# Expert tiles: the place of the next rows' normalisation and copy among the squares

**Profile.** How to read it: one execution, slowest core, us unless ns; L and a number is a source line. 1 busy time by engine, 2 the same in 40 slices (tenths; PEclk the granted TensorE clock), 3 DMA queues, 4 the chain that set the end, 5 groups by cost and what they waited for, 6 DMA issues and landing times.

```text
span 434.9 us, 8824 instructions
## 1 busy us (share of the span) xinstructions
PE 384.4 (88%) x2867; PEld 352.0 (81%) x2868; DVE 264.0 (61%) x533; ACT 211.7 (49%) x409; POOL 235.7 (54%) x247
## 2 busy tenths in 40 slices
PE   4699999989998148899999999999999999999980
PEld 2388888867776038899999999999999999999970
DVE  1768554446778792465666765765666766576660
ACT  2255736425343200656545857455646854664440
POOL 3273663724344064666854687754773773676331
PEclk9999999999999755899999999999999999999995
DMA  7930000000222700134341151441441152102110
GB/s 220 363 141 2 2 2 0 2 0 2 100 100 88 270 39 25 28 120 167 122 147 37 49 186 61 137 155 37 127 138 44 41 201 66 31 25 61 33 42 20
DMA packets 13728, 37.29 MB, mean 86 GB/s; under 512 B 2572, under 2 KB 8079, under 8 KB 11664
## 3 DMA queue, kind: packets, MB, share of 16 engines
q1 hardware_dynamic: 9648, 26.90, 17.7%
q0 software_dynamic: 4064, 10.20, 8.2%
HBM read 28.53 MB, written 9.60 MB: 88 GB/s over the span
## 4 chain that ended last, share of the span: by engine, by line
PE 72%; issue 8%; DVE 6%; ACT 6%; POOL 3%; DMA 2%; DVEq 1%; SPq 0%; POOLq 0%; ACTq 0%
PE bank L694 20%; PE bank L695 18%; PE bank L696 18%; PE bank L699 5%; ACT wh L639 3%; PE bank L881 2%; DVE gate L1177 2%; PE bank L771 2%; ACT gate L647 2%; PE bank L738 2%; POOL wh L430 2%; DMA rows<-x_in_dram 1%; DVE bank L1190 1%; PE bank L809 1%; PE bank L769 1%
## 5 line engine op out<-in xcount | busy, mean ns | idle before, releaser
L694 PE MATMUL bank<-xe_h,wl 128*128 128x256 f32 x320 | 91.5, 286 | 2.7 <-DVE xe_l L1183 1.7
L694 PE MATMUL bank<-wh,hid_l 128*128 128x256 f32 x320 | 91.5, 286 | 0.0
L696 PE MATMUL bank<-xe_h,wh 128*128 128x256 f32 x320 | 90.7, 283 | 0.0
L695 PE MATMUL bank<-xe_l,wh 128*128 128x256 f32 x320 | 90.6, 283 | 0.0
L695 PE MATMUL bank<-wl,hid_h 128*128 128x256 f32 x320 | 89.8, 281 | 0.0
L696 PE MATMUL bank<-wh,hid_h 128*128 128x256 f32 x320 | 89.8, 281 | 0.0
L647 ACT ACTIVATE gate<-bank 128x512 f32<-128x512 f32 x80 | 47.6, 595 | 78.2 <-PE bank L696 77.4
L1190 DVE SCALAR_TENSOR_TENSOR bank<-bank,gate 128x512 f32<-128x512 f32 x80 | 55.9, 699 | 44.3 <-ACT gate L647 44.0
L383 POOL TENSOR_TENSOR wl<-wraw,wh 128x1024 fp32r<-128x1024 f32 x28 | 67.2, 2426 | 1.8 <-ACT wh L639 1.6
L694 PEld LDWEIGHTS bank<-xe_h,wl 128*128 128x128 f32 x320 | 61.8, 193 | 3.8 <-DVE xe_l L1183 1.9
L695 PEld LDWEIGHTS bank<-xe_l,wh 128*128 128x128 f32 x320 | 61.6, 192 | 0.0
(11 more groups left out here) (187 smaller groups left out, 717.4 us busy)
## 6 DMA issues: line engine op xcount, KB each, us to landing
wraw<-fc_dram SPq DMA_DIRECT2D x8, 1024.0 KB, 4.8
wraw<-proj_dram SPq DMA_DIRECT2D x8, 1024.0 KB, 5.0
x_rows<-rows SPq DMA_DIRECT2D x4, 1064.0 KB, 4.1
rows<-x_in_dram SPq DMA_DIRECT2D x8, 512.0 KB, 7.4
fetched<-x_rows,id_in POOLq DMA_INDIRECT x44
out_dram<-gate,id_out POOLq DMA_INDIRECT x40
place_s<-place_dram SPq DMA_DIRECT2D x1, 264.0 KB, 6.3
w_gate_s<-w_gate_dram SPq DMA_DIRECT2D x1, 256.0 KB, 6.2
```

The costliest lines, as they stand in the source:

```text
L694: pe.matmul(dst, lhs[1], rhs[0], start=start, stop=False)
L695: pe.matmul(dst, lhs[0], rhs[1], start=False, stop=False)
L696: return pe.matmul(dst, lhs[0], rhs[0], start=False, stop=stop)
```

**Starting point.**

| | before |
|---|---|
| median of 3 runs | 437.84 us (436.4 to 438.99) |
| profiled execution | 436.53 us, its span 434.9 us |
| TensorE matmul busy | 384.4 us (88%) |
| VectorE busy | 264.0 us (61%) |
| ScalarE busy | 211.7 us (49%) |
| GpSimd busy | 235.7 us (54%) |
| granted TensorE clock, mean | 0.954 |

**Reference program.**

```python
h = jnp.einsum('btd,edh->ebth', x, expert_fc)
h = jnp.square(jax.nn.relu(h))
out_e = jnp.einsum('ebth,edh->ebtd', h, expert_proj)
output = jnp.einsum('ebtd,bte->btd', out_e, mask)
...
x = x + _L0_ffn_ref(_layernorm(x, axis=-1), ...)
```

**Change tried.**

`prepare(t + 1)` on VectorE moves from behind the third pair of squares (n == 2) to behind the second (n == 1). `keep(t + 1)` on ScalarE moves from the end of the tile to behind the first relu and square (n == 0), with its wait for the previous tile's result.

```diff
@@ ScalarE, tile
                         high_weights(*split, n)
                     relu(n)
                     square(n)
-                act.wait_ge(s_res, t + 1)
-                keep(t + 1)
+                    if n == 0:
+                        act.wait_ge(s_res, t + 1)
+                        keep(t + 1)
                 high_x(t + 1)
@@ VectorE, tile
                 for n in range(HP):
                     square(n)
                     low_square(n)
-                    if n == 2:
+                    if n == 1:
                         dve.wait_ge(s_xet, t + 1)
                         prepare(t + 1)
                 low_x(t + 1)
```

**After the run.** Run time went up by 1.6%.

| | before | after |
|---|---|---|
| median, measured side by side, 4 runs each | 438.41 us (436.4 to 439.6) | 444.53 us (442.53 to 446.33) |
| ratio, with its 95% interval | 1 | 1.0165 (1.0128 to 1.0202) |
| profiled execution | 436.53 us, span 434.9 us | 446.33 us, span 444.7 us |
| from the first result addition to the twentieth, traced | 190.09 to 422.38: 232.29 us | 193.10 to 432.19: 239.09 us |

The quotient of the two medians is 1.014, inside the interval of the ratio. The slowest run of before (439.6 us) is faster than the fastest of after (442.53 us). The last row is read from the starts of VectorE's addition of the residual (line 1211 before, 1212 after), one in each tile.

A forecast was written before the change was run, and what follows sets the result against it. TensorE was taken to bound the expert tiles, with waits for normalised rows; 7 x 0.75 = 5.3 us gained, minus some 1 us for late copy and GpSimd disturbance: 437.8 - 4.3 = 433.5 us, range 430.5 to 443 us.

The forecast's parts named there:

- TensorE bounds the expert tiles and waits for the normalised rows in first tiles.: Expert tiles: TensorE runs matmuls back to back; its transposes wait for normalised rows, about 6 us in 7 events.
- Seven first tiles with 0.75 us each, 5.3 us, less about 1 us for disturbance: a gain of 4.3 us.: First tiles of seven experts: 7 x 0.75 = 5.3 us saved, minus some 1 us for late copy and GpSimd disturbance.
- The copy makes everything behind it in a first tile 0.6 us later, at little cost.: ScalarE, first tiles: the 0.60 us copy, ahead of the second weight piece, delays everything behind it by about 0.6 us.
- The normalisation would be asked for at about 306.7 and end near 307.5.: VectorE, first tile: normalising behind the second low part, asked for at about 306.7, ends near 307.5, well ahead of transposes.
- a loss at the seam: Between GpSimd's two subtractions: one half loses, VectorE stands until 309.2, third projection waits about 1 us; 444 us; slower 0.28.
- The third low part slips by less than 1.5 us, which the projections can bear.: VectorE, first tiles: same work in another order, third low part later by under 1.5 us, bearable for the projections.

**Why the prediction was wrong.**

The forecast was 433.5 us in a range of 430.5 to 443; the kernel takes 444.53 us, 1.65% more than before (1.28 to 2.02%), where less was forecast.

**Main cause.** Started while GpSimd subtracts weights, a half of the normalisation of the next rows ended only behind that subtraction or the next one (all 52 such halves in the six traces), and in an expert's first tile the change moved the normalisation from near the end of the second of two subtractions to near its beginning. Before, its two instructions were asked for 0.9 to 1.4 us ahead of that subtraction's end and took 1.4 to 1.85 us together, where they take 0.73 undisturbed; after, they were asked for up to 0.5 us ahead of the seam between the two subtractions, one or both lost the seam, and they took 2.8 to 3.4 us in all six first tiles that have the wait. The rows became ready 9.0 to 9.2 us behind the previous tile's addition, where it had been 9.2 to 9.3, and VectorE stood for that time with the third square behind it (in the tile shown its relu was begun at 313.99, the square at 316.61). With the normalisation moved alone the kernel took 443.67 us; with the residual copy moved alone 437.50 us beside 436.77 us for the kernel before. With the whole change kept and the second subtraction put behind the fetch of the next rows, the pair of instructions took 0.73 to 1.09 us and the kernel 433.04 us.

The accounts agree to within 0.5 us, save for the change itself. What TensorE's weight loads waited for the normalised rows, over the whole trace, before and after:

```profile
PEld bank L881 <- DVE gate L1177: 6.7, 7, 1.1
...
PEld bank L882 <- DVE gate L1178: 6.6, 7, 1.1
```

One of the seven is the first transposes, ahead of the tiles: 0.95 us before, 0.93 after, up to 1.6 in the other kernels. The table leaves it out; the last two columns are differences to the kernel before, the very last from the first to the twentieth addition.

| | loads waited for rows | for low part | sum | difference | tiles measured |
|---|---|---|---|---|---|
| before | 5.8 us | 0 | 5.8 us | | |
| normalisation alone | 5.8 us | 5.5 us | 11.3 us | +5.5 | +5.3 |
| the change | 5.7 us | 5.5 us | 11.2 us | +5.4 | +6.8 |
| copy alone | 6.3 us | 0 | 6.3 us | +0.6 | +0.1 |
| the change, second subtraction later | 0 | 1.1 us | 1.1 us | -4.7 | -4.2 |
| before, second subtraction later | 4.4 us | 0 | 4.4 us | -1.4 | -0.9 |

The 1.4 us that the change has beyond its waits lies in one tile of the profiled execution, which took 15.60 us from addition to addition where the five others took 13.85 to 14.12. It is shown here in consecutive stretches of the after kernel, and below them the same three of the kernel with the normalisation moved alone: us, busy time of each engine with its count, granted clock, DMA share, GB/s.

```profile
276.00:278.00 2.00, 1.10 (x9) 0.71 (x7) 1.97 (x4) 1.37 (x3) 1.03 (x2) 1.00 0.10 12
278.00:280.00 2.00, 1.32 (x7) 1.28 (x7) 1.97 (x4) 0.58 (x1) 1.11 (x2) 0.73 0.77 279
280.00:282.00 2.00, 2.00 (x12) 2.00 (x11) 0.60 (x2) 0.00 (x0) 1.99 (x2) 0.50 0.88 336
...
273.00:275.00 2.00, 1.09 (x10) 0.89 (x9) 2.00 (x3) 1.71 (x4) 1.28 (x2) 1.00 0.00 0
275.00:277.00 2.00, 1.32 (x11) 1.08 (x10) 1.93 (x4) 0.59 (x1) 1.13 (x2) 1.00 0.71 209
277.00:279.00 2.00, 2.00 (x19) 2.00 (x18) 0.95 (x2) 0.00 (x0) 1.72 (x2) 1.00 0.92 384
```

Behind the two waits the granted clock of TensorE fell to 0.50, and TensorE did 12 matmuls in 2 us; in the like stretch of the other kernel, at 1.00, it did 19. That kernel had been busy just as little in the two stretches ahead (1.09 and 1.32 us of 2, beside 1.10 and 1.32) and kept its clock, as did all its six tiles (13.8 to 14.1 us); its profiled execution took 442.34 us, still 5.6 us above the median of before. So the clock is an extra, not the cause, and what makes it fall in one such tile and not in eleven others isn't shown.

Point by point:

- *TensorE bounds the expert tiles and waits for the normalised rows in first tiles.* Right: its matmuls were busy for 226.4 of the 232 us from 190 to 422 us of the kernel before. With that wait gone the tiles took 4.2 us less.
- *Seven first tiles with 0.75 us each, 5.3 us, less about 1 us for disturbance: a gain of 4.3 us.* The wait was real and the count was off: of the 12.0 us in 14 entries, 1.6 us in two belong to the first transposes ahead of the tiles. Six tiles were left, in which the weight loads waited 0.9 to 1.1 us each, 5.8 us in all; in the very first tile, the seventh that splits weights, the normalisation met no subtraction and took 0.73 us. That the tiles took 4.2 us less with the second subtraction out of the way, close to the 4.3 us, is chance: a wrong count, a smaller wait and a deduction that no row gave came together, and it took another edit than the change.
- *The copy makes everything behind it in a first tile 0.6 us later, at little cost.* Right: with the copy moved alone the rest came 0.3 to 0.6 us later, and the time, 437.50 us, can't be told from the 436.77 us of before.
- *The normalisation would be asked for at about 306.7 and end near 307.5.* This step failed. The time of the request was right (6.24 us behind the previous tile's addition, where 306.7 would be 6.3), the duration was not: I took the 0.73 us of an undisturbed tile for it, and it took 2.84 us; the row of this very tile had 1.47 us beside a subtraction, and a second one of 2.4 us was about to begin. The way it would fail was named, as a loss at the seam that makes the third projection wait about 1 us more, with 444 us; the projections' loads waited 0.92 us. But it was given a chance of 0.28, and the range ended at 443, below its own figure.
- *The third low part slips by less than 1.5 us, which the projections can bear.* It slipped by 2.4 to 3.1 us in the six tiles (its end moved from 7.4 to 7.9 us behind the addition to 10.3 to 10.6), since the second subtraction stood in between, and cost TensorE 0.68 us in the tile shown and 5.5 us of late weight loads in six. With the subtraction out of the way it slipped by 0.5 to 0.7 us, and the loads waited 1.1 us in three tiles.

The rival story, that ScalarE's later relus cost the time, is excluded by the copy moved alone. What settles the seam for one side or the other isn't shown; no run varied it alone.

In the twelve first tiles of the after kernel and of the one with the normalisation moved alone, the halves that lost the seam took 2.5 to 3.65 us instead of 0.4 beside subtractions of 2.4 us, while VectorE's square (bank<-bank,gate) kept its 0.70 us beside them (at 312.51 in the after kernel). What sets the two instructions apart isn't shown; no run varied it.

**What to carry to other kernels.**

Before an instruction is moved, look at what the other engines run at its new place, and give it the duration that the trace shows beside that work, not its undisturbed one (here 1.39 to 1.85 us, not 0.73). In these tiles the normalisation was asked for 1.5 to 1.8 us earlier, ahead of a subtraction of 2.4 us instead of during it, and was ready 9.0 to 9.2 us behind the addition all the same, after 9.2 to 9.3; with that subtraction put elsewhere the earlier order paid (433.04 us against 435.75 us without it). What stood behind the normalisation on VectorE was held up with it, the third low part by 2.4 to 3.1 us: here the wait didn't only stay, a second one appeared, 5.5 us of weight loads in six tiles.

**What the runs showed of the hardware.**

- At the seam of two GpSimd subtractions of 2.4 us, back to back, VectorE's waiting instruction wasn't served first as a rule. In twelve first tiles (six with the whole change, six with the normalisation moved alone) VectorE asked for the two halves of the normalisation 0.1 to 1.1 us ahead of the seam: in eight neither half got in, and the first took until both subtractions had ended (2.67 to 3.65 us); in four one half got in and the other took 2.50 to 2.52 us; both halves never got in. The lead alone doesn't settle it: halves asked 0.63 and 0.69 us ahead got in, one at 0.65 didn't. Here are one tile of either kind, from line 1177 of the kernel with the normalisation moved alone:

```profile
L1177 DVE TENSOR_SCALAR gate<-fetched x2: 887/1704/2521, 309.2 to 310.0; 128x256 f32<-128x256 f32 x2
...
L1177 DVE TENSOR_SCALAR gate<-fetched x2: 402/2025/3648, 345.8 to 349.4; 128x256 f32<-128x256 f32 x2
```

- A half that got in cost GpSimd little: its two subtractions took 4.88 to 4.93 us together instead of 4.8.
